# A residual sum of a graph network moved from VectorE to GpSimd

### What is the reference?

```python
# 8 heads of graph attention
x = layernorm(x + attention_heads(x, adj, W_proj, W_att, b_att))
y = x
for l in range(3):                       # three layers
    agg = softmax(masked_scores(y, l)) @ y
    h = layernorm(y + agg) * g1[l] + beta1[l]
    ff = gelu(h @ W1[l] + b1[l]) @ W2[l] + b2[l]
    y = layernorm(h + ff) * g2[l] + beta2[l]
return layernorm(x + y)                  # the end: sum, then layernorm without scale and shift
```

### What was edited?

The four additions xs = xs + xin of a group's last layer are taken out of VectorE's program and put into GpSimd's, directly behind the eight affine operations of that group and ahead of adding the heads. VectorE keeps the four row statistics and what follows. The semaphores that are counted stay the same, and so do the operands.

```diff
@@ GpSimd
+            def end_sum(k, g):
+                pool.wait_ge(s_aff, rank[k, L - 1] * G + g + 1)
+                pool.tensor_tensor(xs[:, k % RS, g, :], xs[:, k % RS, g, :], xin[:, k % RX, g, :], ALU.add)\
+                    .then_inc(s_sum["end"], 1)
+
@@ GpSimd, slot(j)
                 if before and before[1] == L - 1:
                     for g in range(G):
                         affine(*before, g)
+                    for g in range(G):
+                        end_sum(before[0], g)
                 if batch(j - 1):
                     add_heads(*batch(j - 1))
@@ VectorE
-            def end_sum(k):
-                for g in range(G):
-                    dve.wait_ge(s_aff, rank[k, L - 1] * G + g + 1)
-                    dve.tensor_tensor(xs[:, k % RS, g, :], xs[:, k % RS, g, :], xin[:, k % RX, g, :], ALU.add)\
-                       .then_inc(s_sum["end"], 1)
+            def end_stats(k):
                 for g in range(G):
                     dve.wait_ge(s_sum["end"], k * G + g + 1)
                     row_stats("end", k, g, xs[:, k % RS, g, :])
@@ VectorE, slot(j)
                 if before and before[1] == L - 1:
-                    end_sum(before[0])
+                    end_stats(before[0])
```

### Where does the old version spend its time?

One profiled execution on the slowest core, in us unless ns is written; L12 is line 12 of the kernel. 1 busy time (PEld: TensorE's weight loads), 2 busy tenths in 40 slices (PEclk: granted clock), 3 DMA queues, 4 the chain that ended last, 5 costly groups with the idle time before them and its releaser, 6 DMA issues.

```text
span 1784.0 us, 27606 instructions
## 1 busy us (share of the span) xinstructions
PE 1665.6 (93%) x8353; PEld 1424.8 (80%) x8353; DVE 1304.8 (73%) x4974; ACT 1036.9 (58%) x2494; POOL 844.4 (47%) x1001
## 2 busy tenths in 40 slices
PE   4776999999999999999999999999999999999995
PEld 3775888888887888888887888888888778888884
DVE  2467687768679886866869797685868887666776
ACT  4567666665665566566566656656755644353430
POOL 1321444544554544454454445444645545464563
PEclk8566899999999999999999999999999999999998
DMA  5333011102011120201111121111110100000001
GB/s 190 115 97 118 31 42 43 36 12 73 7 43 54 37 78 16 69 7 43 42 42 48 37 60 31 43 42 43 41 31 20 43 25 19 12 12 7 13 13 36
DMA packets 60980, 78.85 MB, mean 44 GB/s; under 512 B 8712, under 2 KB 36640, under 8 KB 60832
## 3 DMA queue, kind: packets, MB, share of 16 engines
q1 hardware_dynamic: 60288, 76.54, 14.0%
q10 hardware_dynamic: 416, 0.52, 0.1%
q0 software_dynamic: 128, 0.02, 0.0%
HBM read 68.31 MB, written 8.75 MB: 43 GB/s over the span
## 4 chain that ended last, share of the span: by engine, by line
PE 70%; DVE 13%; ACT 11%; issue 4%; POOL 2%; DMA 1%; SPq 0%; POOLq 0%; ACTq 0%; DVEq 0%
PE bank L885 27%; PE bank L763 8%; PE bank L765 8%; PE bank L764 8%; PE bank L830 5%; ACT w L621 4%; PE bank L805 4%; PE bank L849 4%; PE bank L818 3%; DVE w L1043 2%; DVE xs L1112 2%; PE bank L858 2%; ACT w L611 1%; ACT w L644 1%; DVE stats_n L1098 1%
## 5 line engine op out<-in xcount | busy, mean ns | idle before, releaser
L885 PE MATMUL bank<-w,gelu 128*128 128x256 f32 x3072 | 730.6, 381 | 2.3 <-DVE xs L1182 2.1
L885 PEld LDWEIGHTS bank<-w,gelu 128*128 128x128 f32 x3072 | 571.6, 190 | 82.9 <-DVE xs L1182 5.1
L661 ACT ACTIVATE gelu<-bank,bias 128x512 f32<-128x512 f32 x384 | 263.8, 687 | 550.6 <-PE bank L765 548.6
L763 PE MATMUL bank<-nT_hi,w_hi 128*128 128x512 f32 x768 | 372.6, 485 | 29.4 <-ACT gelu L661 18.4
L764 PE MATMUL bank<-nT_lo,w_hi 128*128 128x512 f32 x768 | 303.9, 396 | 0.0
L765 PE MATMUL bank<-nT_hi,w_lo 128*128 128x512 f32 x768 | 303.9, 396 | 0.0
L484 POOL TENSOR_TENSOR rstd_n<-vareps_n,half_neg 128x4 f32<-128x4 f32 x96 | 108.2, 1127 | 317.6 <-DVE vareps_n L1106 317.6
L508 POOL TENSOR_TENSOR xs<-xs,gamma 128x256 f32<-128x256 f32 x192 | 150.8, 786 | 156.0 <-PE bank L858 156.0
L1043 DVE CUSTOM_DVE_ANT_0 w<-w,edge 128x128 f32<-128x128 f32 x704 | 211.3, 355 | 17.5 <-DMA w<-head_terms 16.8
L1032 DVE TENSOR_TENSOR nT_lo<-bank,nT_hi 128x512 fp32r<-128x512 f32 x96 | 61.8, 685 | 220.0 <-ACT nT_hi L655 220.0
L621 ACT ACTIVATE w<-w,top,edged 128x128 f32<-128x128 f32 x512 | 203.2, 481 | 0.0
(11 more groups left out here) (106 smaller groups left out, 2382.7 us busy)
## 6 DMA issues: line engine op xcount, KB each, us to landing
w<-head_terms SPq DMA_DIRECT2D x128, 256.0 KB, 4.1
w<-unit_terms SPq DMA_DIRECT2D x48, 256.0 KB, 3.3
xin<-in_x_dram SPq DMA_DIRECT2D x16, 512.0 KB, 5.8
out_dram<-xs SPq DMA_DIRECT2D x16, 512.0 KB, 3.3
adj_in<-in_adj_dram SPq DMA_DIRECT2D x16, 256.0 KB, 6.0
w<-in_L_gnn_W_dram SPq DMA_DIRECT2D x3, 1024.0 KB, 7.7
unit_terms<-endsT SPq DMA_DIRECT2D x192, 0.5 KB
xs<-in_L_gnn_W_dram SPq DMA_DIRECT2D x4, 512.0 KB, 7.9
```

The costliest lines, as they stand in the source:

```text
L661: act.activation(gelu[:, e % RG, :], up_bank[f % 2][:, :], ACT.Gelu, bias=bias1[:, l * FT + f:l * FT + f + 1]).then_inc(s_g, 1)
L763: pe.matmul(dst, a_hi, b_hi, start=first, stop=False)
L885: mm = pe.matmul(half(down_bank[g], g), gelu[:, e % RG, c], w2[:, l, f, :], start=f == 0 and g % 2 == 0, stop=f == FT - 1 and g % 2 == 1)
```

### What were the times without the change?

| | before |
|---|---|
| time, median of 3 (lowest to highest) | 1784.55 us (1783.97 to 1785.54) |
| profiled execution, time / span | 1785.87 us / 1784.0 us |
| TensorE busy | 1665.6 us, 93% |
| VectorE busy | 1304.8 us, 73% |
| ScalarE busy | 1036.9 us, 58% |
| GpSimd busy | 844.4 us, 47% |
| granted TensorE clock, mean | 0.96 of full |

### What was expected?

The prediction took TensorE to set the pace where the change acts. With +1.1 us in the drain and 0 to -1 us in the slots, it forecast 1785.4 us, no measurable change, range 1783.0 to 1788.0 us.

### Did it help?

Change in run time: +0.56%.

The changed kernel took 1792.89 us (median of 6, 1791.76 to 1797.34) against 1784.26 us of the kernel before on the same chips (6 runs): ratio 1.0056, 95% interval 1.0045 to 1.0067. It is slower by 8.6 us at the medians, more than its measurement is uncertain.

The account below looks back on a forecast made before the run.

Parts of the forecast that it names:

- TensorE sets the pace: From 500 us on, TensorE waited only 1.7 us for VectorE's feed-forward sum; relieving VectorE in the slots gives 0 to -1 us.
- A sum costs GpSimd about 0.75 us: In slots ending a group, four sums, some 3 us, fit GpSimd's 3.40 us idle gap; residual moves nothing or a few tenths.
- VectorE's work beside these sums may be slowed ..., about as much as it is relieved of later: In slots ending a group, both engines using SBUF may slow VectorE about as much as it is later relieved.
- The row of the 11.0 us: TensorE's waits for nT_lo from 500 us on, 11.0 us; perhaps a little of them can come back.
- The strongest way to another outcome: Sums slow VectorE's next-unit normalization; nT_lo 0.3 us or more late in each of 16 slots: 1790.7 us; slower by over 0.2%: 0.10.
- The drain: At the kernel's end, four sums follow GpSimd's last shift; last statistics end about 1778.7 instead of 1777.57: +1.1 us.

### Why the prediction missed

The main cause of the 8.6 us: GpSimd's four additions (3.02 us in a slot that ends a group) run at the moment when VectorE takes the attention maxima, and hold up most of its operations on two SBUF tiles: in the slot read four of five took 0.57 to 0.82 us instead of 0.16 to 0.29 us, 1.9 us in all. ScalarE's leaky steps (the activation on the attention scores) wait for these maxima, with gelu and the rounding of the turned activations (nT_hi) behind them in its program; then VectorE makes nT_lo, the remainder of that rounding, and TensorE waits for it: 21.0 us of waits instead of 11.0 from 500 us on.

The prediction, point by point:

- TensorE sets the pace, and VectorE's freed time is worth little by itself, 0 to 1 us. Right in kind: with the sums on GpSimd but behind the addition of the heads, clear of the maxima, the kernel took 1778.33 us against 1782.6, ratio 0.9982 (0.9968 to 0.9996), a gain of about 0.2%, some 3 us.
- A sum costs GpSimd about 0.75 us, and four fit into its idle gap of 3.40 us before the heads are handed over. The size was right (3.02 us for four). How long GpSimd is occupied there matters little: with VectorE's sums left where they were and three powers on 128x4 elements put into the same place of GpSimd's program, 3.10 us, the kernel took 1785.74 us against 1782.6, ratio 1.0018 (1.0005 to 1.0031).
- "VectorE's work beside these sums may be slowed ..., about as much as it is relieved of later": **this is the step that failed.** It set two amounts of busy time against each other (1.9 us lost, some 1.4 us of sums saved) and gave no weight to their places in the program. The time saved lay at the end of VectorE's slot, where TensorE had waited for it 1.7 us in all; the time lost lay ahead of nT_lo, for which TensorE had already waited 11.0 us. A delay there goes straight on to TensorE. The row of the 11.0 us was read, and only as something that might shrink. The price of the delay could be read in the kernel before as well: beside GpSimd's last shift a maximum took 0.82 us, and 0.28 us once GpSimd was idle.
- The strongest way to another outcome, by the prediction, was a slowing of VectorE by the sums, with nT_lo later by 0.3 us in 16 slots and 1790.7 us. The mechanism was nearly this, at too low a chance. What is held up is the maxima, not the normalization; and the delay is no small one in each of 16 slots but about 3 us in each of three stretches, and none behind them, where no heads are worked on (the last feed-forward sum came 9.92 us later, and 9.89 us of it were there at slot 37).
- The drain, where nothing overlaps and the sums on GpSimd were forecast to cost 1.1 us: 0.9 us by the two traces (16.13 us from the last feed-forward sum to the last normalization instead of 15.25 us).

That the additions themselves do it, and not the hand-over of the sum to another engine, is shown by a kernel that kept VectorE's sums and let GpSimd make four additions into a tile that nobody reads: 1805.83 us against 1782.6, ratio 1.013 (1.01 to 1.0161). That the delay goes through ScalarE's queue is shown by moving only its two leaky steps behind nT_hi in the changed kernel: VectorE was held up as before, and the time was 1776.20 us against 1785.94, ratio 0.9947 (0.9927 to 0.9967). With the same order and the sums on VectorE it was 1775.02 us against 1785.87, ratio 0.9934 (0.9916 to 0.9952).

The Trainium skill states in SBUF — State Buffer, under "Who interferes with whom", that a VectorE instruction with two SBUF inputs contends with a GpSimd instruction that reads SBUF. The trace agrees: beside the sums a maximum took 0.81 us instead of 0.29, while nT_lo, which has one input in PSUM, took 1.29 us for two where the sums ran beside it, as without them.

The lists of waits do not account for the whole delay. In the profiled pair the time from slot 9 to the last feed-forward sum grew by 9.97 us, and the waits by 6.4 us; TensorE's same 6194 matmuls were busy for 1237.23 us instead of 1233.85, 3.4 us more. Round the longest waits the granted clock of a 40 us stretch fell from 0.96, 0.96 and 1.00 to 0.91, 0.91 and 0.96, so these 3.4 us are most likely the clock's, which fell where the waits were longer. What stays open: no run took the clock's part away by itself. Which of the four maxima of a slot matters most was not tried either.

### What carries over to other kernels?

Before work goes to an engine that is idle, look at what its neighbour on SBUF does in those microseconds, and follow that work to the engine that sets the pace: 1.9 us of delay ahead of a wait cost more than 1.4 us of relief behind it. The same move, placed a few microseconds later in the idle engine's program, was a small gain. And where an in-order queue has a wait ahead of what the pace-setting engine needs (here two leaky steps ahead of nT_hi), that order is worth trying first: it gave 0.66% without moving any work.

### What did the runs show of the hardware?

- Beside GpSimd's 128x256 f32 additions even VectorE operations on 128x4 elements were held up, 0.57 and 0.65 us instead of 0.16 us. Not every operation was: between two that took 0.65 and 0.81 us a maximum took 0.28 us. GpSimd's own additions were slowed less: 3.02 us for four there, 3.33 us for four that went into a tile nobody reads, and 2.77 us for four where VectorE did little beside them.
- GpSimd's powers on 128x4 elements, 1.0 us each, held up nothing: VectorE's maxima beside them took 0.29 us. The Trainium skill says in SBUF — State Buffer, under "SBUF: two separate sides", that of a GpSimd operation and a VectorE operation with two SBUF inputs the one that starts first has the shared ports "for the whole instruction"; for these powers, which read SBUF too, the measurement shows otherwise. So the duration alone does not decide what the neighbour feels. The powers differ from the additions both in the operation and in the data moved, and no run varied one of them alone.
- The three 40 us stretches with a TensorE wait of 4.2 us had a granted clock of 0.91, 0.91 and 0.96, those with a wait of 3.2 us 0.96, 0.96 and 1.00. The stretches between them, from 220 to 1700 us, had 1.00, that is 2.4 GHz.
